# AdaLN block with gated retention: zero fills, query placements and residual loads of SyncE in another order and other sizes

## What was changed

SyncE fills the second half of element 1's `q_masked` with zeros right behind element 0's fill, and the first half once the weights are split; both come ahead of all placements. The placements then go element 0 first, element 1 next, and all query rows after them (before: the placements of element 1, rows of element 0, the placements of element 0, rows of element 1). The load of `x` for the residual becomes four DMAs of 128 KB for each element, where it was one of 512 KB. The other lines adjust what the semaphores count.

```diff
@@ stage_orders: sync
-            ("queries", 1), (("query_rows", 0), 0), ("queries", 0), (("query_rows", 0), 1), (("query_rows", 1), 0),
+            ("queries", 0), ("queries", 1), (("query_rows", 0), 0), (("query_rows", 0), 1), (("query_rows", 1), 0),
             (("query_rows", 1), 1), (("attention_out", 0), 0), (("attention_out", 0), 1), ("ffn_out", 0), ("ffn_out", 1)],
@@ block.sync
             sp.wait_ge(vec_const, VEC_CONSTANTS)
             zero_by_dma(q_flat[0], q_zeroed[0])
+            zero_by_dma(q_flat[1][:, 4:8], q_zeroed[1])
+            sp.wait_ge(w_rest, 4)
+            zero_by_dma(q_flat[1][:, 0:4], q_zeroed[1])
 
             def queries(e):
 
-                if e == B - 1:
-                    sp.wait_ge(w_rest, 4)
-                    zero_by_dma(q_flat[1], q_zeroed[1])
-                sp.wait_ge(q_zeroed[e], 16)
+                sp.wait_ge(q_zeroed[e], 16 * (e + 1))
                 sp.wait_ge(qT_ready[e], 1)
@@ attention_out
-                sp.dma_start(x1[e], x_tiles[e]).then_inc(x_loaded[e], 16)
+                for t in range(TILES):
+                    sp.dma_start(x1[e][:, t, :], x_tiles[e][:, t, :]).then_inc(x_loaded[e], 16)
@@ block.scalar, decay_products
                     act.wait_ge(q_zeroed[0], 16)
-                    act.wait_ge(q_zeroed[1], 16)
+                    act.wait_ge(q_zeroed[1], 32)
@@ block.vector, add_input
-                dve.wait_ge(x_loaded[e], 32)
+                dve.wait_ge(x_loaded[e], 16 + 16 * TILES)
```

## The program it belongs to

```python
mod = (silu(c) @ wmod).reshape(16, 6, 1, -1)
sa, ca, ga, sb, cb, gb = (mod[:, i] for i in range(6))
ga, gb = (sign(g) * maximum(abs(g), 0.25) for g in (ga, gb))     # sign(0) = 1
h = layernorm(x) * (1 + ca) + sa
q, k, v = rmsnorm(h @ Wq), rmsnorm(h @ Wk), rmsnorm(h @ Wv)
gt = log_sigmoid(h @ Wgt) / 16                                   # one log decay per head and token
# per head and chunk: o = (q k^T * exp(bc_i - bc_j) * causal) v + (q exp(bc)) S;  S = exp(B) S + k_dec^T v
o = rmsnorm(chunk_gate_retention(q, k, v, gt, 64))
x = x + ga * ((silu(h @ Wg) * o) @ Wo)
h = layernorm(x) * (1 + cb) + sb
xr, xk = (mu * h + (1 - mu) * shift(h) for mu in (mu_r, mu_k))   # shift: the token before
x = x + gb * (sigmoid(xr @ W_r.T) * (square(relu(xk @ W_k.T)) @ W_v.T))
```

## The kernel as it stood

| | |
|---|---|
| time, median of 3 runs | 141.68 us (140.79 to 142.61) |
| the profiled execution's own time | 141.2 us |
| its span on the slowest core (core 1) | 139.6 us |
| spans of the eight cores | 136.5 to 139.6 us |
| TensorE matmul busy | 121.4 us (87%) |
| VectorE / ScalarE / GpSimd busy | 89.0 / 79.5 / 29.4 us |
| DMA | 12.46 MB, mean 89 GB/s |
| chain that ended last, by engine | PE 49%, DMA 12%, SPq 12%, DVE 9%, issue 9%, ACT 6% |

### Profiler output for the unedited kernel

One profiled execution on the slowest core, in us unless ns is written; L12 is line 12 of the kernel. 1 busy time (PEld: TensorE's weight loads), 2 busy tenths in 40 slices (PEclk: granted clock), 3 DMA queues, 4 the chain that ended last, 5 costly groups with the idle time before them and its releaser, 6 DMA issues.

```text
span 139.6 us, 4356 instructions; the slowest of 8 cores (136.5 to 139.6 us)
## 1 busy us (share of the span) xinstructions
PE 121.4 (87%) x1589; PEld 80.2 (57%) x1591; DVE 89.0 (64%) x192; ACT 79.5 (57%) x149; POOL 29.4 (21%) x57
## 2 busy tenths in 40 slices
PE   0989999999994698399999199999999799999990
PEld 0367688889982558133555053545476464767980
DVE  5468865598488474755455605325648599899673
ACT  5754999983787969074754213687230714838500
POOL 5655600000000003300000000078970020110070
PEclk9995599999999867557999978999999999999999
DMA  2999999706945445000009200000000000000026
GB/s 33 184 286 331 230 299 345 258 5 190 304 114 82 71 67 86 18 0 0 12 14 253 54 5 0 5 5 5 0 5 0 0 2 0 0 0 0 7 75 225
DMA packets 10661, 12.46 MB, mean 89 GB/s; under 512 B 1840, under 2 KB 7568, under 8 KB 10640
## 3 DMA queue, kind: packets, MB, share of 16 engines
q1 hardware_dynamic: 10640, 12.18, 32.4%
HBM read 5.79 MB, written 1.05 MB: 49 GB/s over the span
## 4 chain that ended last, share of the span: by engine, by line
PE 49%; DMA 12%; SPq 12%; DVE 9%; issue 9%; ACT 6%; DVEq 1%; ACTq 0%
SPq L484 8%; PE ps L1069 8%; PE ps L1005 7%; DMA q_masked<-chunk_decay 6%; PE ps L1039 5%; PE ps L1029 4%; PE ps L1080 4%; PE ps L990 4%; DMA wmod_or_x<-in_L_wmod 4%; PE ps L1059 3%; PE ps L897 3%; SPq L500 2%; PE ps L1108 2%; PE ps L815 2%; PE ps L1054 2%
## 5 line engine op out<-in xcount | busy, mean ns | idle before, releaser
L1335 DVE TENSOR_TENSOR x_buf<-ps,x_buf 128x512 f32<-128x512 f32 x16 | 11.1, 692 | 20.1 <-PE ps L1005 20.0
L741 ACT ACTIVATE x_buf<-ps,kv_scale_log 128x512 f32<-128x512 f32 x16 | 11.0, 685 | 17.8 <-PE ps L990 17.8
L815 PE MATMUL ps<-chunk_keep 128*128 128x512 bf16 x34 | 11.1, 486 | 3.5 <-DVE chunk_keep L1145 3.5
L1005 PE MATMUL ps<-q_masked,k_buf 64*64 64x256 f32 x128 | 11.5, 434 | 0.0
L629 ACT ACTIVATE arg_rhs<-mask_rhs,head_bias 128x512 bf16<-128x512 bf16 x16 | 10.8, 711 | 0.0
L591 POOL TENSOR_TENSOR h_buf<-late,h_buf 128x512 f32<-128x512 f32 x2 | 2.5, 1271 | 37.8 <-ACT chunk_decay L730 37.8
L815 PEld LDWEIGHTS ps<-chunk_keep 128*128 128x128 bf16 x35 | 4.1, 120 | 9.3 <-issue 7.5
L990 PE MATMUL ps<-arg_rhs,arg_lhs 128*64 128x512 bf16 x32 | 7.0, 431 | 2.3 <-DMA arg_rhs<-split 2.3
L572 POOL TENSOR_TENSOR w_o_gated<-w_o,gate 128x512 f32<-128x512 f32 x1 | 1.3, 1273 | 33.9 <-ACT gate L678 33.9
L1039 PE MATMUL ps<-x_buf,v_pairs 64*32 64x64 f32 x512 | 7.5, 228 | 0.0
L1039 PEld LDWEIGHTS ps<-x_buf,v_pairs 64*32 64x32 f32 x512 | 4.8, 109 | 4.3 <-issue 4.3
(11 more groups left out here) (187 smaller groups left out, 305.7 us busy)
## 6 DMA issues: line engine op xcount, KB each, us to landing
q_masked<-chunk_decay SPq DMA_DIRECT2D x2, 2048.0 KB, 9.4
wmod_or_x<-in_L_wmod SPq DMA_DIRECT2D x4, 256.0 KB, 7.4
q_masked<-late SPq DMA_DIRECT2D x16, 64.0 KB, 2.5
wmod_or_x<-in_L_attn_x SPq DMA_DIRECT2D x2, 512.0 KB, 5.1
out<-k_buf SPq DMA_DIRECT2D x3, 256.0 KB, 2.2
x_buf<-in_L_attn_x SPq DMA_DIRECT2D x2, 256.0 KB, 4.0
x_buf<-in_L_attn_x SPq DMA_DIRECT2D x1, 512.0 KB, 7.6
wmod_or_x<-in_L_wmod SPq DMA_DIRECT2D x1, 512.0 KB, 10.2
```

The costliest lines, as they stand in the source:

```text
L741: a.activation(probs[e][:, u % 2, :], bank(e, 2), ACT.Exp, scale=1.0 / GATE_NORM, bias=kv_scale_log[e][:, t:t + 1]).then_inc(decay_ready[e ...
L815: mm(dst, chunk_keep[:, 0:P], chunk_keep[:], start=True, stop=True)
L1005: last = mm(bank(e, r)[chunk_rows(c), 0:SCORE_COLS].rearrange("p (h n) -> p h n", h=GROUP), kT[e][chunk_rows(r), half, cols], q_masked[e][ ...
L1335: v.tensor_tensor(part, scores_of(e), part, ALU.mult).then_inc(probs_ready[e], 1)
```

## On the chip

Run time went down by 3.0%.

The new kernel takes 138.38 us (median of 9 runs), against 142.10 us for the kernel before in the same comparison (10 runs). The ratio is 0.9698, 95% interval 0.9639 to 0.9758: faster by 3.0%, or 4.3 us (3.4 to 5.1) of 142.10 us. In some executions of either kernel the cores of a die show a lower clock and the time is longer; the medians take in some of these and the ratios don't, so a ratio differs a little from the quotient of its medians (0.974 here).

A forecast was written before the change was run, and what follows sets the result against it. The prediction took SyncE's queue to bound the kernel where the change acts. Its terms summed to 2.4 + 1.0 + 1.0 - 0.4 = 4.0 us, giving 137.7 us, between 135.3 and 140.6 us.

The forecast's parts named there:

- The wait for the query rows: Ahead of the loop, TensorE waits for query rows last in SyncE's queue; the whole wait goes, 2.4 us on the typical core.
- the early half of the zero fill: On SyncE, element 0's placements issue from about 33 us while the remaining megabyte lands; element 1's follow from 38 us.
- The clock behind that wait: Behind the wait, clock at half speed for 4.3 us may stay up without the gap: up to 2.1 us, 1.0 counted.
- The stop in the loop: TensorE's second stop, 2.3 us behind the residual's load, is a held-up instruction fetch; smaller transfers gain 1.0 of about 3.4 us.
- ScalarE's constants: In the loop's first steps, ScalarE has constants to make, which takes 0.4 us off the gain.
- The way to a slower kernel: Earlier fill and spaced loads hold up fetches: 3 us among projections, doubled stop in the loop, no clock gain; about 144.6 us.

The follow-up runs named there:

- run 16: Not a follow-up run: in "It had run 16 products", TensorE on core 2 executed 16 products with two columns each, with the order alone changed.

## Looking back

### Why the prediction was right on the whole, and where its terms were off

The main cause of the 3.0% is two separate stops of TensorE, one removed and one shortened, each with a low clock behind it. The wait for the query rows, ahead of the loop over exponents, scores and values, fell from a median of 2.40 us to nothing. The stop inside the loop, beside the load of `x` for the residual, fell from 2.28 to 1.34 us. With SyncE's order changed alone the kernel took 139.09 us (ratio 0.9875); with the residual's loads split alone it took 139.58 us (ratio 0.9865); with both 138.38 us (ratio 0.9698).

- **The wait for the query rows.** The prediction said that TensorE waits 2.4 us on the typical core for rows that stand last in SyncE's queue, and that all of it goes. That held: the median of the eight cores fell from 2.40 to 0.00 us. The sixth row was issued 6 to 10 us earlier (median 57.0 to 49.0 us), and the products of each chunk's keys and values, TensorE's work ahead of the wait, ended where they had (56.69 and 56.77 us).
- **Which part of the new order does it.** The prediction's times for the rows counted on the early half of the zero fill: with only 1 MB left to land, element 1's placements were to follow from 38 us. Without the early half, with the 2 MB filled in one DMA behind the split weights and all placements and rows after it, no core waited more than 0.10 us for the rows. That leaves the order: element 0's placements need only the first fill and now go out while the second lands, where SyncE used to stand idle for 8.2 us until the second fill was done and then issued all sixteen. The early half adds slack alone. No run moved the rows without the placements, so how much of the 6 to 10 us each of the two moves gives is not measured apart.
- **The clock behind that wait.** The prediction counted 1.0 us, thinking that the clock might stay at its upper level once the gap was gone. It was mis-sized, and its mechanism was wrong: the clock dropped with TensorE at work. With both parts of the change it was at 0.50, the lower level of 1.2 GHz, for at least 2 us between 55 and 62 us on every core; with the order alone it went on core 2 from 1.00 (54 to 55 us) to 0.50 (56 to 57 us) while TensorE was busy without a break. The trace before could have told: the prediction read core 1, but on cores 0, 2, 3 and 7 the clock stood at 0.50 in the last whole microsecond of work ahead of the wait. What the change did was to let the clock rise sooner. From the first exponents to the first scores the median core took 3.72 us where it had taken 4.28: 0.56 us.
- **The stop in the loop.** The prediction took the 2.3 us ahead of the head-epsilon products (two products in the loop that bring in the epsilon of the heads' norm) for an instruction fetch behind the residual's load, and counted 1.0 us for the shorter queue and the clock behind it. The mechanism held and the size was too small. With the order changed alone the stop stayed at 2.17 us. With the loads split alone the stop fell from a median of 2.28 to 1.04 us and the stretch behind it, up to the first head-norm product, from 3.10 to 2.35 us, 2.0 us together; the time fell by 1.9 us (1.0 to 2.8). With both parts of the change the profile shows 0.94 and 0.57 us; four of the eight cores still took 2.70 to 3.45 us for that stretch. With the loads moved behind the stop as well, the stop was 0.38 us and the kernel 135.73 us.
- **ScalarE's constants.** The prediction set 0.4 us against the gain because ScalarE has constants to make in the loop's first steps. That step failed: from 58 to 74 us the trace after shows no wait of TensorE for ScalarE on any core, and from the first scores to the stop the median core took 14.02 us before and 13.70 us after.
- **The way to a slower kernel.** The prediction feared a stop of 3 us among the projections, from the earlier fill, and a doubled one in the loop. From 14 to 50 us the trace after lists no stop of TensorE put down to issue on any core, and the one in the loop became shorter.
- **The order's share.** By its terms the prediction gave the order 2.4 + 1.0 - 0.4 = 3.0 us and the loads 1.0 us. Measured alone, the order gave 1.8 us (1.0 to 2.5) and the loads 1.9 us. That the sum came out near is in part luck: the two errors have opposite signs, as have two within the order's terms, the clock's gain counted 0.4 us too high and the 0.4 us taken off for ScalarE that never came. In the order's profile TensorE ended 2.8 us earlier; the stretch behind the stop was 0.5 us longer than before, 3.59 us against 3.10. Whether the order lengthens it or executions differ by that much isn't settled: there is one profile of each kernel.

That the stop is a fetch is read from three things together: the profile knows no semaphore or engine that ends it; on all eight cores of all six profiles it ends 1.34 to 1.74 us behind the end of a 16 KB packet of an instruction queue; and that packet comes sooner, and the stop shrinks, when the residual's loads are split (4.65 us behind the packet before it, against 6.53 us) or moved away (4.19 us). No run changed the instruction stream itself. The Trainium skill, in "Runtime: NRT & Kernel Launch", section "Instruction fetch mechanics", says that an engine's sequencer refills its instruction memory in blocks of 16 KiB through a DMA queue of its own, and that crossing a block's border is mostly hidden. On the first the trace agrees: the page of the profile shows 13 packets of queue q8 with 0.21 MB in all, 16 KB each. At that section's 256 instructions to a block, TensorE's 1,591 matmuls and 1,591 weight loads would make 12.4 blocks (an estimate from that section of the Trainium skill). On the second it agrees only with the loads moved away, where the stop was 0.38 us; with a load of 1 MB beside it the stop was 2.28 us, and there the measurement decides.

### What to carry to other kernels

A DMA queue that one engine feeds is a serial resource with a price per issue (0.6 to 0.8 us for most placements and rows here): put what the next stage waits for in an order in which no wait for a large fill stands ahead of small transfers that are already due. Look where bulk loads lie beside a busy engine's "issue" stops: split them, or better move them behind the stop when their data is needed late, as the residual's was (landed by about 78 us and first used at 99 us; 135.73 us, ratio 0.9631, against 138.38 us, ratio 0.9698, in separate comparisons, with intervals that just overlap). Time each half of a double change alone before saying which of them made the gain.

### What the runs showed of the hardware that was not expected

- The granted clock of TensorE fell from 1.00 (54 to 55 us) to 0.50 (56 to 57 us) on core 2 with the order alone changed, though the profile counts the engine as busy without a break from 50 to 60 us. It had run 16 products with two columns each (53.3 to 55.2 us) and was in a run of 128 small ones of 64x32.
- Two loads of 512 KB and eight of 128 KB move the same bytes at about the same place, and the stop beside them was 2.28 against 1.04 us. SyncE issued the eight over 5.0 us and the two over 1.4 us (core 1). That points to how much was queued at once, rather than to how many bytes there were.
- TensorE's stop ended 1.34 to 1.74 us behind the end of one 16 KB packet of an instruction queue, on all eight cores of six kernels, while its length went from 0.11 to 3.13 us.
- Taking 1 MB of DMA traffic out of the 70 to 76 us stretch and putting it at 80 us cost TensorE nothing there: it was busy for 4.00 of 4.00 us with the DMA engines at 62%.
